# A vision tower on one core: two buffers of gathered tiles in place of four, four of weighed tiles in place of two, and earlier writes of index and corner weights

## The chip, the cores and the metric

The kernel runs on one core of a Trainium2 chip. Five engines work on it side by side, each through its own list of instructions in order, tied together by semaphores: TensorE (PE), VectorE (DVE), ScalarE (ACT), GpSimd (POOL) and SyncE (SP). The metric is the device time of one execution in microseconds (us), the median of several runs. A profile is one more execution, with every instruction's start and length.

## The reference, cut to what matters

32 images of 64 channels and 128 x 128 pixels. For each of 1024 grid points of an image the first stage finds 8 sampling points near it, reads four neighbouring pixels for each of them, weighs the four by the point's position between them, makes keys and values of the result and lets the grid point attend to its 8 samples:

```python
off = (h @ W_o2 + b_o2).reshape(B, Nq, NHEAD, 2) * OFFSET_SCALE
sampling_points = ref[:, :, None, :] + off * scale
sampled = bilinear_sample(feature_map, sampling_points)      # 4 gathered pixels, 4 corner weights
keys = jnp.einsum('bnpc,dc->bnpd', sampled, W_k)
values = jnp.einsum('bnpc,dc->bnpd', sampled, W_v)
...
attn = jax.nn.softmax(scores, axis=-1)
out = jnp.einsum('bnhp,bnphd->bnhd', attn, v).reshape(B, Nq, C)
```

After it come, per image, a mixing layer (a running sum over the 1025 positions, then a gated two-layer network) and a layer of 32 experts of which each position uses one.

## The kernel before, in words

Two images make a pair; 16 pairs run through a pipeline of iterations. In iteration `it` the sampling stage works on pair `it`, the mixing layer ("part 1") on the pair before and the expert layer ("part 2") on the one before that; "q0" and "q1" prepare the sampling points of the two images of the next pair. Iterations 2 to 14 are one loop of instructions, 0, 1 and the last ones stand by themselves.

An iteration has 32 slots. The order of the work within an engine is fixed by tables: for each slot they name the steps of part 1, part 2, q0 and q1, and PE, DVE and ACT each write their share of a slot's steps in the tables' order. The sampling stage has 16 tiles of 128 grid points, 8 of each image. For tile n (in slot 2n):

- POOL gathers it: eight indirect DMAs (L453), one a sample, 128 rows of 1 KB each, into slot n % RING of `gathered`. Before that it waits until tile n - RING has been weighed (`weighted`), and ahead of tiles 0 and 8 also for the image's `index`.
- DVE weighs it (`weigh`, L1025): two multiplications of `gathered` with the corner weights `mix` (in PSUM) into buffer n % 2 of `weighed`. It waits for the eight gathers, for `mix`, and (`points_full`) until PE has read the buffer's last tile.
- PE transposes it (`sample`, L516): 16 transposes of `weighed` that add up the four corners in `points_ps`.
- ACT copies it out of PSUM (`copy_points`, L704) into `sampled_t`; PE then makes keys and values of two tiles (`project`, L528), DVE scores them (`score`, L1037 to L1045) in slots 1, 5, 9, ..., ACT takes the exponentials (L709), and DVE sums up (`attend`, L1053 to L1067) in slots 3, 7, 11, ...

`commit_points` (L1004 to L1013, on DVE) writes one image's gather indices and corner weights out of the points that `sampling_points` left in `corner` and `sides` (slots 15 and 31). `COMMIT_AT` sets its slots: 22 for the next pair's first image, 11 for this pair's second image.

Slot 19 on PE has the centring of the gated network's input (`cenf0`, `cenf1`, L468); ACT reads it (L724, L725), PE forms the variance (`varf0`, `varf1`, slot 20), ACT makes the inverse deviation (L730, L732) and DVE the input (`ffn_input`, L1137).

Of the kernel before, what the change touches and what calls it, by code (L numbers as in the profile page):

```python
# [14 lines left out]
P = 128  # L15
C = 64
# [4 lines left out]
HEADS = 8  # L21
DH = C // HEADS
OFF = 16
PATCH = 4 * C
# [5 lines left out]
EH = 16  # L30
BLOCKS = EXPERTS * EH // P
IMAGE_ROWS = (SIDE - 1) * SIDE
RING = 4
MASKED = 3.0e38
EPS = 1e-5

# [48 lines left out]
}  # L85


COMMIT_AT = (22, 11)

QUERIES_AT = (17, 1)  # L90

# [58 lines left out]
def vit_kernel(nc, pixels, grid, cls, weights, vectors, consts, shape_vectors, out):  # L150
# [40 lines left out]
    with ExitStack() as ctx:  # L191
        def sb(name, shape, dt=F32):
            return ctx.enter_context(nc.sbuf_tensor(name, shape, dt))

        def signal(name, per=1):
            return Signal(ctx.enter_context(nc.semaphore(name)), per)
# [12 lines left out]
        image_base = sb("image_base", [P, 1])  # L209

        gathered = sb("gathered", [P, RING, HEADS * PATCH])
        weighed = sb("weighed", [P, 2, HEADS * PATCH])
        sampled_t = sb("sampled_t", [P, 2, HEADS // 2, P])
        products = sb("products", [P, 2, HEADS, C])
        scores = sb("scores", [P, 2, HEADS, HEADS])
# [58 lines left out]
        folded = signal("folded")  # L274
        slot_gathered = [signal(f"slot_gathered{k}", PAIR_TILES // RING * HEADS * 16) for k in range(RING)]
        tiles_started = signal("tiles_started", PAIR_TILES)
        weighted = signal("weighted", PAIR_TILES)
        points_full = signal("points_full", PAIR_TILES)
# [45 lines left out]
        ident = c_sb[:, C_IDENT, :]  # L324
# [5 lines left out]
        def corners_of(s):  # L330

            return gathered[:, s, :].rearrange("p (j e q c) -> p j e q c", e=2, q=4, c=C)

        def weighed_of(n):

            return weighed[:, n % 2, :].rearrange("p (j q e c) -> p j q e c", q=4, e=2, c=C)

        def fill(eng, it, part, name, *inputs):

# [39 lines left out]
        def samples_in(it):  # L379
            return not isinstance(it, int) or it < pairs  # L380
# [59 lines left out]
        def _(pool):  # L440
            def iteration(it):
                if not samples_in(it):
                    return
                for n in range(PAIR_TILES):
                    if n % TILES == 0:
                        pool.wait_ge(index_ready.sem, index_ready.at(it, n // TILES + 1))

                    pool.wait_ge(weighted.sem, weighted.at(it, n - RING + 1))

                    pool.sem_inc(tiles_started.sem, 1)  # L450
                    for k in range(HEADS):
                        at = (n % TILES) * HEADS + k
                        pool.indirect_dma_start(  # L453
                            gathered[:, n % RING, k * PATCH:(k + 1) * PATCH], None, pixels,
                            bass.IndirectOffsetOnAxis(ap=index[:, n // TILES, at:at + 1], axis=0),
                        ).then_inc(slot_gathered[n % RING].sem, 16)

# [4 lines left out]
        def _(pe):  # L462
# [46 lines left out]
            def sample(it, n):  # L509

                pe.wait_ge(weighted.sem, weighted.at(it, n + 1))
                pe.wait_ge(points_copied.sem, points_copied.at(it, n))
                for j in range(HEADS // 2):
                    for q in range(4):
                        at = (4 * j + q) * 2 * C
                        mm = pe.matmul(points_ps[:, j * P:(j + 1) * P],  # L516
                                       weighed[:, n % 2, at:at + 2 * C], ident, is_transpose=True,
                                       start=(q == 0), stop=(q == 3))
                mm.then_inc(points_full.sem, 1)

# [102 lines left out]
            def iteration(it):  # L623
                for j in range(SLOTS):
                    if samples_in(it) and j % 2 == 0:
                        sample(it, j // 2)
                    if samples_in(it) and j % 4 == 3:
                        project(it, j // 4)
                    for part, names in stages(it, j):
                        if part == 1:  # L630
                            part1(it, names)
                        elif part == 2:
                            part2(it, names)
                        else:
                            prepare(it, part, names[0])
# [255 lines left out]
        def _(dve):  # L891
# [109 lines left out]
            def commit_points(it, b):  # L1001


                dve.tensor_scalar(index[:, b, :], corner[:, :, 0], image_base[:, 0:1], None,  # L1004
                                  ALU.add).then_inc(index_ready.sem, 1)
                wt = mix[:, b, :, :, :].rearrange("p t h (y x) -> p (t h) y x", y=2)
                for y in range(2):
                    ins = dve.tensor_tensor(wt[:, :, y, :], sides[:, :, :, 0].rearrange("p s n -> p n s"),
                                            sides[:, y, :, 1].unsqueeze(2).broadcast_to([P, TILES * HEADS, 2]),
                                            ALU.mult)  # L1010
                ins.then_inc(mix_ready.sem, 1)
                dve.wait_ge(index_ready.sem, index_ready.at(it, b + 1))
                step(dve.tensor_scalar(image_base[:, :], image_base[:, :], float(IMAGE_ROWS), None, ALU.add))  # L1013


            def weigh(it, n):

                b, t, s = n // TILES, n % TILES, n % RING
                dve.wait_ge(slot_gathered[s].sem, slot_gathered[s].at(it, (n // RING + 1) * HEADS * 16))
                dve.wait_ge(mix_ready.sem, mix_ready.at(it, b + 1))  # L1020
                dve.wait_ge(points_full.sem, points_full.at(it, n - 1))
                g, to = corners_of(s), weighed_of(n)
                wt = mix[:, b, t, :, :].rearrange("p (j e) q -> p j e q", e=2)
                for e in range(2):
                    ins = dve.tensor_tensor(to[:, :, :, e, :], g[:, :, e, :, :],  # L1025
                                            wt[:, :, e, :].unsqueeze(3).broadcast_to([P, HEADS // 2, 4, C]), ALU.mult)
                ins.then_inc(weighted.sem, 1)
# [162 lines left out]
            def iteration(it):  # L1190
# [3 lines left out]
                for j in range(SLOTS):  # L1194
                    if samples_in(it) and j % 2 == 0:
                        weigh(it, j // 2)
# [6 lines left out]
                    for b in range(2):  # L1203
                        if f"q{b}" in parts:
                            for name, stage in (("grid_corners", grid_corners), ("features", features),
                                                ("normalised", normalised), ("gelu", gelu),
                                                ("sampling_points", sampling_points)):
                                if j == vector_at[f"{name}{b}"]:
                                    stage(it, b)
                    if "q0" in parts and j == COMMIT_AT[0]:  # L1210
                        commit_points(it + 1, 0)
                    if samples_in(it) and j == COMMIT_AT[1]:
                        commit_points(it, 1)
# [159 lines left out]
```

## Time and profile before

| | |
|---|---|
| median of 3 runs | 4010.7 us (3996.26 to 4027.18) |
| the profiled execution | 4025.44 us, of which its span is 4023.1 us |
| PE busy | 2607.0 us (65%) |
| DVE busy | 2364.5 us (59%) |
| POOL busy | 2119.5 us (53%), nearly all of it in 2048 gathers |
| ACT busy | 1348.2 us (34%) |
| mean granted clock of TensorE | 0.808 |

Busy time is the time in which an engine runs an instruction. A row of a timeline shows an instruction's start, its length, engine and line, what it writes and reads, and in brackets how long its engine had been idle and whose semaphore ended that; "remote" stands for a semaphore whose sender the view does not find, "issue" for a start that no wait explains. PE's starts are measured, the ends of its matmuls modelled.

### The profile page before, as it was taken

What the parts mean: (1) busy time and instruction counts of PE and PEld (TensorE: products, weight loads), DVE (VectorE), ACT (ScalarE), POOL (GpSimd) and SP (SyncE); (2) the same over time, 40 slices, a digit from 0 to 9 for tenths busy, and PEclk for the clock granted to TensorE, in tenths of its full rate; (3) what the DMA queues carried; (4) which work ended last, traced back from release to release, by engine and by line L of the source; (5) the groups of instructions that cost most, each with busy time, mean ns of one, the idle gap of its engine ahead of it and who ended that gap; (6) DMA issues with size and microseconds to landing.
All of it is one profiled execution on the core that took longest, in us unless ns stands there. A gap on an engine that the chain in (4) does not pass through costs nothing.

```text
span 4023.1 us, 33400 instructions
## 1 busy us (share of the span) xinstructions
PE 2607.0 (65%) x10424; PEld 1669.4 (41%) x10424; DVE 2364.5 (59%) x3124; ACT 1348.2 (34%) x2326; POOL 2119.5 (53%) x2052
## 2 busy tenths in 40 slices
PE   2557557575666757557674766758557675766688
PEld 2334334353434535344443534535334453433443
DVE  3646557565556747557564656747556574655671
ACT  1324223342323424223342423324223342423364
POOL 4464655556465554656455466545646556365600
PEclk6778778787778878778787878878778886878899
DMA  4232222223222232322223233222322223122200
GB/s 129 70 95 69 89 79 78 81 74 96 66 83 85 72 94 68 94 83 77 79 73 95 65 87 91 73 81 73 95 77 79 82 74 96 60 83 76 82 16 11
DMA packets 139082, 314.68 MB, mean 78 GB/s; under 512 B 68896, under 2 KB 69152, under 8 KB 134816
## 3 DMA queue, kind: packets, MB, share of 16 engines
q0 software_dynamic: 98304, 268.57, 23.1%
q1 hardware_dynamic: 40736, 45.58, 3.7%
q8 instruction: 23, 0.38, 0.0%
q14 instruction: 19, 0.16, 0.0%
HBM read 305.62 MB, written 8.40 MB: 78 GB/s over the span
## 4 chain that ended last, share of the span: by engine, by line
another core or an unknown queue 37%; DVE 30%; PE 14%; issue 11%; ACT 8%; DVEq 0%; DMA 0%; ACTq 0%; SPq 0%
DVE weighed L1025 7%; PE points_ps L516 4%; DVE scores L1060 3%; PE work_ps L468 3%; PE work_ps L497 3%; DVE scores L1040 2%; DVE products L1037 2%; DVE products L1053 2%; PE kv_ps L528 1%; DVE state_p L1098 1%; ACT rs L725 1%; PE work_ps L576 1%; DVE state_q L1095 1%; DVE state_o L1085 1%
## 5 line engine op out<-in xcount | busy, mean ns | idle before, releaser
L453 POOL DMA_INDIRECT gathered<-pixels,index x2048 | 2119.3, 1035 | 1720.0 <-issue 618.6
L516 PE MATMUL points_ps<-c_sb,weighed 128*128 128x128 f32 x4096 | 579.4, 303 | 172.0 <-DVE weighed L1025 140.2
L516 PEld LDWEIGHTS points_ps<-c_sb,weighed 128*128 128x128 f32 x4096 | 538.5, 159 | 283.2 <-DVE weighed L1025 177.6
L1025 DVE TENSOR_TENSOR weighed<-gathered,mix 128x1024 f32<-128x1024 f32 x512 | 600.6, 1215 | 13.4 <-issue 6.9
L528 PE MATMUL kv_ps<-kv_sb,sampled_t 128*128 128x256 f32 x2048 | 503.9, 401 | 140.8 <-issue 83.0
L704 ACT ACTIVATE sampled_t<-points_ps 128x512 f32<-128x512 f32 x256 | 152.9, 597 | 1266.0 <-remote 768.7
L528 PEld LDWEIGHTS kv_ps<-kv_sb,sampled_t 128*128 128x128 f32 x2048 | 404.6, 202 | 237.9 <-issue 114.5
L1037 DVE TENSOR_TENSOR products<-kv_ps,queries 128x1024 f32<-128x1024 f32 x128 | 156.1, 1219 | 412.4 <-remote 325.0
L1053 DVE TENSOR_TENSOR products<-kv_ps,probs 128x1024 f32<-128x1024 f32 x128 | 156.1, 1220 | 357.9 <-ACT probs L709 344.5
L468 PE MATMUL work_ps<-hn,w_sb 128*128 128x512 f32 x544 | 311.6, 694 | 83.6 <-issue 57.6
L606 PE MATMUL work_ps<-nm,w_sb 128*128 128x512 f32 x544 | 282.7, 601 | 5.6 <-DVE xm L1188 1.7
L491 PE MATMUL work_ps<-c_sb,grid_px 128*128 128x128 f32 x256 | 61.6, 389 | 323.9 <-ACT rs L730 243.2
L1060 DVE TENSOR_REDUCE scores<-products 128x128 f32<-128x1024 f32 x128 | 246.3, 1924 | 0.0
L613 PE MATMUL work_ps<-moe_hidden,w_sb 128*128 128x512 f32 x544 | 239.6, 593 | 0.0
L468 PE MATMUL work_ps<-rs,c_sb 128*128 128x512 f32 x136 | 100.9, 836 | 211.1 <-issue 131.6
L832 ACT ACTIVATE moe_hidden<-work_ps,v_sb 128x512 f32<-128x512 f32 x272 | 186.7, 687 | 122.7 <-PE work_ps L607 117.7
L1137 DVE TENSOR_TENSOR hn<-xc,rs 128x512 f32<-128x512 f32 x34 | 23.5, 693 | 330.1 <-ACT rs L732 330.1
L576 PE MATMUL work_ps<-wide,w_sb 128*128 128x512 f32 x272 | 151.6, 710 | 74.9 <-DVE rs L1148 65.3
L468 PEld LDWEIGHTS work_ps<-hn,w_sb 128*128 128x128 f32 x544 | 102.4, 214 | 215.0 <-issue 130.1
L491 PEld LDWEIGHTS work_ps<-c_sb,grid_px 128*128 128x128 f32 x256 | 40.9, 196 | 358.4 <-issue 328.6
L769 ACT ACTIVATE wide<-work_ps,fold 128x512 f32<-128x512 f32 x136 | 90.1, 684 | 271.5 <-remote 223.1
L497 PE MATMUL work_ps<-w_sb,grid_t 128*128 128x128 f32 x512 | 115.0, 416 | 84.6 <-ACT grid_t L670 82.3
(168 smaller groups left out, 3386.3 us busy)
## 6 DMA issues: line engine op xcount, KB each, us to landing
grid_px<-grid SPq DMA_DIRECT2D x32, 1024.0 KB
gathered<-pixels,index POOLq DMA_INDIRECT x2048
out<-rm SPq DMA_DIRECT2D x32, 256.0 KB
w_sb<-weights SPq DMA_DIRECT2D x1, 2176.0 KB, 7.7
moe_hidden<-consts SPq DMA_DIRECT2D x1, 512.0 KB, 8.4
attended<-cls SPq DMA_DIRECT2D x1, 512.0 KB, 12.0
c_sb<-consts SPq DMA_DIRECT2D x1, 192.0 KB, 8.4
s_sb<-shape_vectors SPq DMA_DIRECT2D x1, 96.0 KB, 8.5
```

Of the source, the lines that this page charges most:

```text
L453: pool.indirect_dma_start(gathered[:, n % RING, k * PATCH:(k + 1) * PATCH], None, pixels, bass.IndirectOffsetOnAxis(ap=index[:, n // TILES ...
L468: pe.matmul(bank, lhsT, rhs, start=True, stop=True).then_inc(filled_now, 1)
L497: mm = pe.matmul(bank[:, t * P:(t + 1) * P], grid_t[:, 4 * h + t, :], w(W_QO), start=True, stop=True)
L516: mm = pe.matmul(points_ps[:, j * P:(j + 1) * P], weighed[:, n % 2, at:at + 2 * C], ident, is_transpose=True, start=(q == 0), stop=(q == 3))
L528: mm = pe.matmul(kv_ps[:, 2 * (n % 2) + j // 2, (j % 2) * 2 * P:(j % 2 + 1) * 2 * P], sampled_t[:, n % 2, j, :], kv_sb[:, :], start=True, ...
L576: mm = pe.matmul(bank, w(W_DN + k), hidden[:, 4 * h + k, :], start=(k == 0), stop=(k == 3))
L606: pe.matmul(bank, w(W_MU + k), nm[:, cols(h)], start=True, stop=False)
L613: mm = pe.matmul(bank, w(W_MD + k), moe_hidden[:, k, :], start=False, stop=(k == 2 * BLOCKS - 1))
L1025: ins = dve.tensor_tensor(to[:, :, :, e, :], g[:, :, e, :, :], wt[:, :, e, :].unsqueeze(3).broadcast_to([P, HEADS // 2, 4, C]), ALU.mult)
L1037: step(dve.tensor_tensor(products[:, :, :, :], kv[:, :, 0:C].rearrange("p (t k) n -> p t k n", t=2), queries[:, b, t:t + 2, :].unsqueeze(2 ...
L1053: dve.tensor_tensor(products[:, :, :, :].rearrange("p t k (h d) -> p (t k) h d", h=HEADS), kv[:, :, C:2 * C].rearrange("p k (h d) -> p k h ...
L1060: mark(dve.tensor_reduce(scores[:, :, :, :].rearrange("p t k h -> p t (k h)"), products[:, :, :, :].rearrange("p t k c -> p t c k"), AX_X, ...
```

## The change

`gathered` has two slots in place of four: POOL may gather tile n as soon as tile n - 2 is weighed (before: n - 4). `weighed` has four buffers in place of two: DVE may weigh tile n when PE has transposed tile n - 4 (before: n - 2). Both arrays together take as much memory as before. `commit_points` moves from slot 22 to 18 (next pair's first image) and from slot 11 to 2 (this pair's second image).

```diff
-RING = 4
+RING = 2
+WEIGHED = 4
...
-COMMIT_AT = (22, 11)
+COMMIT_AT = (18, 2)
...
-        weighed = sb("weighed", [P, 2, HEADS * PATCH])
+        weighed = sb("weighed", [P, WEIGHED, HEADS * PATCH])
...
-            return weighed[:, n % 2, :].rearrange("p (j q e c) -> p j q e c", q=4, e=2, c=C)
+            return weighed[:, n % WEIGHED, :].rearrange("p (j q e c) -> p j q e c", q=4, e=2, c=C)
...
-                                       weighed[:, n % 2, at:at + 2 * C], ident, is_transpose=True,
+                                       weighed[:, n % WEIGHED, at:at + 2 * C], ident, is_transpose=True,
...
-                dve.wait_ge(points_full.sem, points_full.at(it, n - 1))
+                dve.wait_ge(points_full.sem, points_full.at(it, n - WEIGHED + 1))
```

The diff adds a line near the top, so every line below it has a number higher by one in the changed kernel.

On DVE in the loop, before, the second image's commit (L1004 to L1013) stands in slot 11, behind an `attend` (L1053 to L1067) and ahead of the weighing of tile 6:

```order
L1053 TENSOR_TENSOR products<-kv_ps,probs 128x1024
L1057 TENSOR_REDUCE prob_sum<-probs 128x16
L1060 TENSOR_REDUCE scores<-products 128x128
L1063 RECIPROCAL prob_sum<-prob_sum 128x16
L1067 TENSOR_TENSOR attended<-scores,prob_sum 128x2x64
L1004 TENSOR_SCALAR index<-corner,image_base 128x64
L1008 TENSOR_TENSOR mix<-sides 128x64x2 x2
L1013 TENSOR_SCALAR image_base<-image_base 128x1
L1021 REGISTER_ALU
L1025 TENSOR_TENSOR weighed<-gathered,mix 128x16x64 x2
```

In the changed kernel it stands in slot 2, behind the weighing of tile 1 and the grid's corners (L953, L955):

```order
L1026 TENSOR_TENSOR weighed<-gathered,mix 128x16x64 x2
L950 ISA
L953 TENSOR_TENSOR grid_px<-grid_px,s_sb 128x2048
L955 TENSOR_TENSOR grid_px<-grid_px 128x8x128
L1005 TENSOR_SCALAR index<-corner,image_base 128x64
L1009 TENSOR_TENSOR mix<-sides 128x64x2 x2
L1013 REGISTER_ALU
L1014 TENSOR_SCALAR image_base<-image_base 128x1
```

It has moved ahead by nine slots; the weighing of tile 6 now follows its `attend` directly.

The next pair's first image was committed on DVE in slot 22, behind the weighing of tile 11 and ahead of the gated network's input (L1137):

```order
L1045 TENSOR_TENSOR scores<-scores,top 128x128
L1025 TENSOR_TENSOR weighed<-gathered,mix 128x16x64 x2
L1004 TENSOR_SCALAR index<-corner,image_base 128x64
L1008 TENSOR_TENSOR mix<-sides 128x64x2 x2
L1013 TENSOR_SCALAR image_base<-image_base 128x1
L1137 TENSOR_TENSOR hn<-xc,rs 128x512 x2
```

In the changed kernel that is slot 18, behind the weighing of tile 9 and ahead of an `attend` (L1054) and of tile 10:

```order
L1046 TENSOR_TENSOR scores<-scores,top 128x128
L1026 TENSOR_TENSOR weighed<-gathered,mix 128x16x64 x2
L1005 TENSOR_SCALAR index<-corner,image_base 128x64
L1009 TENSOR_TENSOR mix<-sides 128x64x2 x2
L1014 TENSOR_SCALAR image_base<-image_base 128x1
L1053 REGISTER_ALU
L1054 TENSOR_TENSOR products<-kv_ps,probs 128x1024
```

Two weighings, of tiles 10 and 11, now come after this commit that came before it.

## Rows read from the trace of the kernel before

**Rows 1.** The page: the span and the weighing's group (busy, mean ns, idle before it).

```profile
span 4023.1 us, 33400 instructions
...
L1025 DVE TENSOR_TENSOR weighed<-gathered,mix 128x1024 f32<-128x1024 f32 x512 | 600.6, 1215 | 13.4 <-issue 6.9
```

**Rows 2.** Waits: engine, line, releaser, us in total, times, longest.

```profile
POOL gathered L453 <- DVE weighed L1025: 568.4, 93, 21.3
POOL gathered L453 <- DVE index L1004: 532.9, 17, 37.0
...
ACT sampled_t L704 <- remote: 768.7, 70, 38.8
...
DVE hn L1137 <- ACT rs L732: 330.1, 31, 29.4
```

**Rows 3.** Windows: length, busy us and count of PE, PEld, DVE, ACT, POOL; clock, DMA, GB/s.

```profile
1081.00:1111.00 30.00, 27.31 (x124) 19.27 (x125) 22.77 (x35) 18.03 (x34) 0.00 (x0) 0.88 0.11 35
1111.00:1157.00 46.00, 41.52 (x159) 24.98 (x159) 41.66 (x48) 19.00 (x28) 36.33 (x32) 0.96 0.31 87
1157.00:1204.00 47.00, 13.70 (x47) 8.10 (x45) 13.29 (x18) 2.77 (x5) 32.23 (x33) 0.64 0.32 93
```

**Rows 4.** Timeline of PE: start, length, line, count.

```profile
1155.85 1.91 PE L516 MATMUL points_ps<-c_sb,weighed 128*128 128x128 f32 x16
...
1171.97 1.91 PE L516 MATMUL points_ps<-c_sb,weighed 128*128 128x128 f32 x16
```

**Rows 5.** Timeline of ACT: the copies of tiles 8, 9 and 10.

```profile
1146.41 0.60 ACT L704 ACTIVATE sampled_t<-points_ps 128x512 f32<-128x512 f32 x1 [4.89 <-PE points_ps L516]
...
1166.16 0.60 ACT L704 ACTIVATE sampled_t<-points_ps 128x512 f32<-128x512 f32 x1 [13.35 <-remote]
...
1204.09 0.60 ACT L704 ACTIVATE sampled_t<-points_ps 128x512 f32<-128x512 f32 x1 [15.07 <-remote]
```

**Rows 6.** Timeline of POOL: a run's first gather, a slowed one, its last.

```profile
1111.22 0.95 POOL L453 DMA_INDIRECT gathered<-pixels,index  x1 [33.55 <-DVE index L1004]
...
1161.24 2.62 POOL L453 DMA_INDIRECT gathered<-pixels,index  x1 [0.31 <-issue]
...
1198.04 0.95 POOL L453 DMA_INDIRECT gathered<-pixels,index  x1 [0.31 <-issue]
```

**Rows 7.** Another run's last gather on POOL, and ACT's copies behind two runs.

```profile
1076.72 0.95 POOL L453 DMA_INDIRECT gathered<-pixels,index  x1 [0.30 <-issue]
...
1081.63 0.60 ACT L704 ACTIVATE sampled_t<-points_ps 128x512 f32<-128x512 f32 x1 [9.44 <-remote]
...
2402.36 0.60 ACT L704 ACTIVATE sampled_t<-points_ps 128x512 f32<-128x512 f32 x1 [19.95 <-remote]
```

**Rows 8.** Timeline of DVE: weighings of tiles 0, 2, 4, 6, 9, 10, 11; neighbours.

```profile
1032.48 2.35 DVE L1025 TENSOR_TENSOR weighed<-gathered,mix 128x1024 f32<-128x1024 f32 x2
...
1048.57 2.35 DVE L1025 TENSOR_TENSOR weighed<-gathered,mix 128x1024 f32<-128x1024 f32 x2
...
1093.60 2.35 DVE L1025 TENSOR_TENSOR weighed<-gathered,mix 128x1024 f32<-128x1024 f32 x2
...
1110.97 2.35 DVE L1025 TENSOR_TENSOR weighed<-gathered,mix 128x1024 f32<-128x1024 f32 x2
...
1151.87 2.35 DVE L1025 TENSOR_TENSOR weighed<-gathered,mix 128x1024 f32<-128x1024 f32 x2
...
1158.50 2.34 DVE L1025 TENSOR_TENSOR weighed<-gathered,mix 128x1024 f32<-128x1024 f32 x2
...
1178.84 1.22 DVE L1037 TENSOR_TENSOR products<-kv_ps,queries 128x1024 f32<-128x1024 f32 x1 [14.53 <-remote]
...
1181.98 2.34 DVE L1025 TENSOR_TENSOR weighed<-gathered,mix 128x1024 f32<-128x1024 f32 x2
1184.24 0.24 DVE L1004 TENSOR_SCALAR index<-corner,image_base 128x64 int32<-128x64 f32 x1
...
1184.86 0.14 DVE L1013 TENSOR_SCALAR image_base<-image_base 128x1 f32<-128x1 f32 x1
```

## The prediction

> **What bounds the kernel now.** The page comes first: no engine is near its limit, so the time goes into waits. The view of waits, read next, is where to look: ACT sits 768.7 us before the copy of the transposed tile (L704), "remote", in 70 waits; DVE sits 330.1 us before the gated network's input (L1137), 31 waits, two an iteration, so some 21 us in each [rows 2]. POOL sits 532.9 us for an index (17 times, so once an iteration and some 31 us each) and 568.4 us for a weighing [rows 2].
>
> Then the windows of one iteration of the loop, 243 us long. Between 1081 and 1111 us POOL does nothing and PE is busy for 27.3 of 30 us. Between 1111 and 1157 POOL gathers, PE is busy for 41.5 of 46 us and DVE for 41.7. Between 1157 and 1204 POOL gathers as before, but PE is busy for only 13.7 of 47 us, DVE for 13.3, ACT for 2.8 [rows 3]. That stretch is the loss. The timelines tell what it waits for. The transposes of tile 9 end, as modelled, at 1155.85 + 1.91 = 1157.76 [rows 4]; ACT, idle, copies them at 1166.16 [rows 5], 8.4 us late. Those of tile 10 end at 1173.88 [rows 4], and the copy starts at 1204.09 [rows 5], 30.2 us late. Tile 8's copy, at 1146.41, came on time and the view names PE as its releaser [rows 5]. So PE's results, or the news of them, come late, and all engines but POOL stand still.
>
> What ends the wait? POOL's run of gathers that began at 1111.22 ends at 1198.04 + 0.95 = 1198.99 [rows 6], and the copy follows 5.1 us later. The run that ended at 1076.72 + 0.95 = 1077.67 is followed, 4.0 us later, by a copy at 1081.63 for which ACT had sat 9.44 us [rows 7]. Another iteration has the same wait, 19.95 us at 2402.36 [rows 7]. While DVE is busy, POOL's gathers are slowed (36.33 us for 32 in the second window, 1.14 each, against 32.23 for 33, 0.98 each, in the third [rows 3]) and PE's results come on time. My reading: when POOL issues gathers without a break for some ten microseconds, PE's results are held back, DVE then has nothing to do, so nothing breaks POOL's run, and all wait until POOL has no further tile it may gather. How far POOL may run then sets the length of the standstill, and that is what RING sets.
>
> **The change, part by part**, for one iteration, with the weighings where they stand now.
>
> *The late run* (the term that decides). Now, tile 8 waits for the index of slot 11 until 1111.22 [rows 6], with four tiles' room open; from there POOL gathers tiles 8 to 15, 64 gathers, allowed by the weighings of tiles 4 to 11. With two slots the weighings of 4 to 11 allow tiles 6 to 13, and the index is no bar (tile 8 needs the weighing of tile 6, in slot 12; the commit stands in slot 2). So POOL starts when tile 4 is weighed, 1093.60 + 2.35 = 1095.95 [rows 8], 15.3 us earlier, and has one tile less to do before it must wait for tile 11's weighing. Tile 11 may start after tile 9's weighing, 1151.87 + 2.35 = 1154.22, and tile 12 after tile 10's, 1160.84 [rows 8], so both follow each other: 16 x 1.25 = 20.0 us (0.95 + 0.30 a gather [rows 6]), and 2.62 - 0.95 = 1.67 us for the one that is slowed [rows 6]: the run ends at about 1176 in place of 1199, and the copy would come 5.1 us behind it, at 1181: 23 us earlier. That is the upper bound. The lower: score and weighing of tile 11 come from 1178.84 to 1184.32 [rows 8], and free tile 13 for POOL; if its 10.0 us hold PE's results up again, they come at 1184.3 + 10.0 + 5.1 = 1199.4, 4.7 us earlier. I take **-16 us**, nearer to the upper end, since POOL's break from 1176 to 1184 is longer than the 4.0 and 5.1 us after which results came out.
>
> *The early stretch.* POOL now gathers from 1096 to 1111, where it was idle and PE ran freely [rows 3]. Nothing, if it goes as between 1111 and 1148; 9.4 us, if it goes as in the wait at 1081.63 [rows 7]. I take **+3**: DVE is busy for 22.8 of 30 us here [rows 3], nearer to the second window than to the third.
>
> *The other runs.* Weighings 12 to 15 and 0 to 3 allow four gathers each time, before and after the change, from the same moments; a run as long follows. 0, bounds -2 to +2.
>
> *Gathers that come too late.* Nothing covers them now but two tiles' time. Tile 2: weighing 0 ends at 1034.83, weighing 2 starts at 1048.57 [rows 8], 13.7 us; eight gathers, one of them slowed, take 11.7, so 2.0 us are left for the landing, which no row shows. Tile 6 has 1110.97 - 1095.95 = 15.0 us [rows 8]. Four tiles (2, 6, 10, 14) are as near. 0 to 4 us, I take **+1**. Who is behind the waiting DVE: PE's transposes, and POOL's next tile but one.
>
> *The commits.* One costs 1184.24 to 1185.00, 0.8 us of DVE [rows 8]. In slot 22 it lay in an idle stretch (DVE then waits 21 us for L1137), in slot 18 it stands ahead of tiles 10 and 11: **+0.8**. From slot 11 to slot 2 it only changes place among busy work. Bounds -0.8 to +1.6.
>
> *Four weighed buffers.* The weighings wait 13.4 us in all, most of it ended by no semaphore [rows 1]: DVE does not wait for PE's transposes, so nothing is gained: 0, at best -0.8 an iteration.
>
> Sum: -16 + 3 + 1 + 0.8 = -11.2 us an iteration; the wait stands in some 15 of 16 iterations (31 waits at L1137 [rows 2]): -168 us. The profiled execution took 4025 us (span 4023.1 [rows 1] and 2.3 around it), so 3857 us; it lies 15 us above the median, so I say **3850 us**. The own range of this case, with the late run at -22 and at -8 and 2 or 6 us of cost, is 3725 to 3995.
>
> **The rivals.**
>
> *No change.* The standstill has another cause, and POOL's run only happens to end near it. Speaks for it: the trace names no releaser ("remote"), and at 1146.41 a copy was on time with POOL 35 us into its run [rows 5, 6]. Against it: two runs that are each followed by the release within 4.0 to 5.1 us [rows 5 to 7]. Then the late run's term is nought and the waits that go from POOL's list were harmless: +1.8 x 15 = +27, 4040 us from the median. The Trainium skill has such a rule: SBUF — State Buffer, section "Who interferes with whom", says that DMA never contends with a compute engine and that PE and ACT never wait on anyone. By that rule the sum would be this rival's; the coincidences speak against it here, but no row names the path.
>
> *Slower.* Place: slots 8 to 13. POOL's run from 1096 is in one piece through PE's expert layer, so results are held back there as they are at 1081.63, and tile 13's gather keeps the late standstill nearly whole: 9.4 - 4.7 + 4 + 0.8 = +9.5 us, x 15 = +143, 4155 us. It decides once the new wait is longer than what the late one loses. For it: the margins of tiles 2 and 6 [rows 8]. Against it: the DVE work of those slots, which slows POOL.
>
> *More is gained.* The break lets all results out and tile 9's 8.4 us go too: -23 - 8.4 + 4 = -27, x 15 = -411, some 3600 us. DVE's wait of 330.1 us [rows 2] is nearly all that the late run costs, so this is the end.
>
> **How the numbers follow.** Forecast 0.60, no change 0.15, slower 0.15, more 0.10. One per cent, which I take as what this measurement can tell, puts the bounds at 3971 and 4051. Faster: 0.53 of the forecast's 0.60 and all of the last, 0.63; same: 0.07 of the forecast, and 0.13 of the second, 0.20; slower: the third, and the rest of the second, 0.17. The range, 3700 to 4070, leaves out most of the slower case and of the largest gain.
>
> **What would show it.** POOL's waits: the index gone, "weighed" larger, no run of 64 gathers. ACT's copy of tile 10 comes within 15 us of its transposes, not 30; DVE's wait at L1137 falls from 330 us to some 100. The weighings wait for gathers by a microsecond or so in tiles 2, 6, 10 and 14. New "remote" waits of ACT in slots 8 to 12 would be the early stretch's cost. I am wrong in the mechanism if PE's results stay late by 30 us though POOL's run ends earlier, and wrong in size if tile 13's gather carries the standstill on.

## The result and the profile after

The changed kernel takes **3745 us** (median of 10 runs, 3737 to 3789), the kernel before 4013 us beside it: a ratio of 0.936, interval 0.932 to 0.939, 268 us less. The ratio is taken from the means of the undisturbed runs, so it is not quite the 0.933 of the medians. The prediction said 3850 us, in a range from 3700 to 4070: the sign and the place were right; its sum was a gain of 168 us, and the gain is 268.

The page of the changed kernel, beside [rows 1]; its fourth part says how much of the chain of work that ended last lies on what.

```profile
span 3740.4 us, 33452 instructions
...
DVE 29%; another core or an unknown queue 27%; PE 19%; issue 12%; ACT 6%; POOL 2%; DMA 1%; DVEq 0%; ACTq 0%; POOLq 0%
...
L1026 DVE TENSOR_TENSOR weighed<-gathered,mix 128x1024 f32<-128x1024 f32 x512 | 600.8, 1215 | 33.9 <-DMA gathered<-pixels,index 27.7
```

The same line of the chain, of the kernel before:

```profile
another core or an unknown queue 37%; DVE 30%; PE 14%; issue 11%; ACT 8%; DVEq 0%; DMA 0%; ACTq 0%; SPq 0%
```

"Another core or an unknown queue" is, on one core, a wait that a semaphore's update ended, with no instruction found that had just made that update: here PE's results that come late. Before, the chain lay 0.37 x 4023.1 = 1489 us on it, now 0.27 x 3740.4 = 1010 us. That is where the time came from: 479 us of such waits left the chain, and work that they had covered took some 200 us of it. The busy time of PE, DVE and ACT hardly changed. TensorE's mean granted clock rose from 0.808 to 0.841, but PE's busy time fell by only 39.5 us (2607.0 to 2567.5), so by that count faster matmuls are a small part of the gain at most.

The waits after (engine, line, releaser, us in total, times, longest; beside [rows 2]):

```profile
POOL gathered L454 <- DVE weighed L1026: 760.6, 115, 20.2
...
ACT sampled_t L705 <- remote: 709.2, 71, 24.3
...
DVE hn L1138 <- ACT rs L733: 87.4, 16, 18.9
...
POOL gathered L454 <- DVE index L1005: 37.2, 1, 37.2
```

POOL's wait for an index is down from 532.9 us to the one of the first iteration, and its wait for a weighing rose from 568.4 to 760.6. ACT's unexplained wait fell by 60 us only, while DVE's wait at the gated network's input fell from 330.1 to 87.4: results still come late nearly as long in all, but more often while another engine has work.

Two iterations show how. The first is one of the four in which tile 10's result still comes very late. Windows (length; busy us and count of PE, PEld, DVE, ACT, POOL; clock, DMA, GB/s), beside [rows 3]:

```profile
1024.00:1086.00 62.00, 54.90 (x214) 32.79 (x212) 55.37 (x67) 25.12 (x37) 48.89 (x44) 0.94 0.31 89
1086.00:1116.00 30.00, 9.79 (x32) 6.01 (x32) 9.41 (x9) 2.90 (x6) 20.38 (x20) 0.72 0.32 92
```

The standing stretch with PE at a third or less lasts 30 us, not 47. The timelines of that stretch (start, us, engine, line, idle before and releaser), POOL first, then DVE, PE and ACT:

```profile
1020.36 0.95 POOL L454 DMA_INDIRECT gathered<-pixels,index  x1 [17.98 <-DVE weighed L1026]
1023.56 0.95 POOL L454 DMA_INDIRECT gathered<-pixels,index  x1 [2.25 <-issue]
...
1086.86 2.77 POOL L454 DMA_INDIRECT gathered<-pixels,index  x1 [0.30 <-DVE weighed L1026]
...
1111.23 0.94 POOL L454 DMA_INDIRECT gathered<-pixels,index  x1 [0.30 <-issue]
1131.35 0.95 POOL L454 DMA_INDIRECT gathered<-pixels,index  x1 [19.18 <-DVE weighed L1026]
```

```profile
1086.52 2.29 DVE L953 TENSOR_TENSOR grid_px<-grid_px,s_sb 128x2048 f32<-128x2048 f32 x1
...
1099.20 2.34 DVE L1026 TENSOR_TENSOR weighed<-gathered,mix 128x1024 f32<-128x1024 f32 x2
```

```profile
1096.80 1.91 PE L517 MATMUL points_ps<-c_sb,weighed 128*128 128x128 f32 x16
...
1090.37 0.60 ACT L705 ACTIVATE sampled_t<-points_ps 128x512 f32<-128x512 f32 x1 [12.67 <-remote]
...
1115.76 0.60 ACT L705 ACTIVATE sampled_t<-points_ps 128x512 f32<-128x512 f32 x1 [15.54 <-remote]
```

POOL's run is still 64 gathers in all but one piece, tiles 6 to 13, from 1020.36 to 1112.17. It starts 59.1 us after the iteration's first copy (at 961.3); before, the run of tiles 8 to 15 started 74.2 us after it (1111.22 and 1037.0). The transposes of tile 10 end, as modelled, at 1098.71 and are copied at 1115.76, 17.1 us late, not 30.2 [rows 4, 5]. DVE's weighing of tile 11 ended at 1101.54, before tile 12's gathers were through, so tile 13 followed without a break: the case that the prediction kept as its lower bound.

Most iterations go another way. Before, tile 10's copy is 28 to 31 us late in 14 of the 16; now it is 17 to 29 us late in four, and less than 10 us in 12. In seven of these 12 POOL's run does break ahead of tile 13, for 9.1 to 9.6 us. One of the seven (POOL, PE, ACT, DVE):

```profile
1537.90 0.95 POOL L454 DMA_INDIRECT gathered<-pixels,index  x1 [0.30 <-issue]
1548.04 1.38 POOL L454 DMA_INDIRECT gathered<-pixels,index  x1 [9.19 <-DVE weighed L1026]
```

```profile
1536.64 1.91 PE L517 MATMUL points_ps<-c_sb,weighed 128*128 128x128 f32 x16
```

```profile
1541.79 0.60 ACT L725 ACTIVATE xc<-work_ps 128x512 f32<-128x512 f32 x1 [11.45 <-remote]
...
1543.72 0.63 ACT L705 ACTIVATE sampled_t<-points_ps 128x512 f32<-128x512 f32 x1
```

```profile
1544.89 2.35 DVE L1026 TENSOR_TENSOR weighed<-gathered,mix 128x1024 f32<-128x1024 f32 x2
```

POOL has to stop at 1538.85, as tile 13 needs the weighing of tile 11. ACT gets PE's next late result at 1541.79, 2.9 us after the stop, and copies tile 10 at 1543.72, 5.2 us after its transposes; DVE then weighs tile 11 until 1547.24, and POOL goes on. This is the break on which the prediction built its late run. The other five of the 12 have no break of that length ahead of tile 13.

### The profile page after: what moved, and what is told of

The parts are those of the page before. It is cut to its first block, busy times and chain, and to the rows that moved or that the text cites. A ratio compares the mean times of both kernels' runs of the same rounds, so it can differ in the third digit from the quotient of the medians.

```text
span 3740.4 us, 33452 instructions
## 1 busy us (share of the span) xinstructions
PE 2567.5 (69%) x10424; PEld 1645.9 (44%) x10424; DVE 2367.6 (63%) x3124; ACT 1344.1 (36%) x2326; POOL 2142.1 (57%) x2052
## 3 DMA queue, kind: packets, MB, share of 16 engines
q0 software_dynamic: 98304, 268.57, 24.9%
## 4 chain that ended last, share of the span: by engine, by line
DVE 29%; another core or an unknown queue 27%; PE 19%; issue 12%; ACT 6%; POOL 2%; DMA 1%; DVEq 0%; ACTq 0%; POOLq 0%
DVE weighed L1026 7%; PE work_ps L469 5%; PE points_ps L517 4%; DVE scores L1061 3%; PE kv_ps L529 3%; DVE scores L1041 2%; DVE products L1038 2%; DVE products L1054 2%; POOL gathered L454 2%; PE work_ps L498 2%; PE work_ps L577 2%; PE work_ps L614 2%; DMA gathered<-pixels,index 1%; DVE state_p L1099 1%
## 5 line engine op out<-in xcount | busy, mean ns | idle before, releaser
L454 POOL DMA_INDIRECT gathered<-pixels,index x2048 | 2141.9, 1046 | 1431.2 <-DVE weighed L1026 760.6
L517 PE MATMUL points_ps<-c_sb,weighed 128*128 128x128 f32 x4096 | 565.0, 298 | 159.7 <-DVE weighed L1026 131.3
L517 PEld LDWEIGHTS points_ps<-c_sb,weighed 128*128 128x128 f32 x4096 | 525.0, 156 | 269.9 <-DVE weighed L1026 167.5
L529 PE MATMUL kv_ps<-kv_sb,sampled_t 128*128 128x256 f32 x2048 | 513.3, 405 | 159.4 <-issue 137.5
L1026 DVE TENSOR_TENSOR weighed<-gathered,mix 128x1024 f32<-128x1024 f32 x512 | 600.8, 1215 | 33.9 <-DMA gathered<-pixels,index 27.7
L1054 DVE TENSOR_TENSOR products<-kv_ps,probs 128x1024 f32<-128x1024 f32 x128 | 156.3, 1221 | 349.5 <-ACT probs L710 306.7
L1061 DVE TENSOR_REDUCE scores<-products 128x128 f32<-128x1024 f32 x128 | 245.7, 1920 | 0.0
L498 PE MATMUL work_ps<-w_sb,grid_t 128*128 128x128 f32 x512 | 99.0, 369 | 138.9 <-ACT grid_t L671 127.6
L614 PEld LDWEIGHTS work_ps<-moe_hidden,w_sb 128*128 128x128 f32 x544 | 103.8, 191 | 131.0 <-issue 131.0
L1041 DVE TENSOR_REDUCE scores<-products 128x128 f32<-128x1024 f32 x128 | 156.2, 1220 | 4.4
L498 PEld LDWEIGHTS work_ps<-w_sb,grid_t 128*128 128x128 f32 x512 | 90.2, 272 | 149.7 <-ACT grid_t L671 135.8
L577 PEld LDWEIGHTS work_ps<-wide,w_sb 128*128 128x128 f32 x272 | 58.2, 225 | 205.6 <-issue 177.2
```

The costliest lines, as they stand in the source:

```text
L454: pool.indirect_dma_start(gathered[:, n % RING, k * PATCH:(k + 1) * PATCH], None, pixels, bass.IndirectOffsetOnAxis(ap=index[:, n // TILES ...
L498: mm = pe.matmul(bank[:, t * P:(t + 1) * P], grid_t[:, 4 * h + t, :], w(W_QO), start=True, stop=True)
L517: mm = pe.matmul(points_ps[:, j * P:(j + 1) * P], weighed[:, n % WEIGHED, at:at + 2 * C], ident, is_transpose=True, start=(q == 0), stop=( ...
L529: mm = pe.matmul(kv_ps[:, 2 * (n % 2) + j // 2, (j % 2) * 2 * P:(j % 2 + 1) * 2 * P], sampled_t[:, n % 2, j, :], kv_sb[:, :], start=True, ...
L577: mm = pe.matmul(bank, w(W_DN + k), hidden[:, 4 * h + k, :], start=(k == 0), stop=(k == 3))
L614: mm = pe.matmul(bank, w(W_MD + k), moe_hidden[:, k, :], start=False, stop=(k == 2 * BLOCKS - 1))
```

## The experiments

The times below are medians; the kernel before took 4010.9 to 4015.4 us in the three batches. "Bar" is POOL's wait for the second half's index.

### The parts of the change

**ring_alone**: the kernel before, with

```diff
-RING = 4
+RING = 2
```

> Two slots of gathered tiles alone; two weighed buffers and the commits in slots 22 and 11 as before. Theory of the early start: what counts is that POOL no longer waits 31 us for the index of tile 8; with two slots tile 8 waits for the weighing of tile 6 in slot 12, after the commit of slot 11, so the index is no bar here either: 3745 us (3700 to 3800), as the whole change. Theory of the room: POOL may run two tiles less far: the same 3745. Theory that the four weighed buffers did it: 4010.

Measured: **3702.5 us**, ratio 0.924 [0.918, 0.930]. One edit does all of it, and more.

**commits_alone**: the kernel before, with

```diff
-COMMIT_AT = (22, 11)
+COMMIT_AT = (18, 2)
```

> The commits in slots 18 and 2 alone; four slots of gathered tiles and two weighed buffers as before. Theory of the early start: the index is there when tile 4 is weighed, so the gathers that the weighings of tiles 4 to 11 allow begin some 15 us earlier and run as in the whole change, however many slots there are: 3745 us (3700 to 3800). Theory of the room, which is the one of my prediction: POOL still runs four tiles ahead, so the standstill keeps its length: 4010 (3950 to 4050).

Measured: **3765.9 us**, ratio 0.944 [0.937, 0.951]. With all four slots kept, an earlier index brings 245 of the 268 us. So the number of slots alone does not set the length of the standstill, as the prediction had it; when the run starts counts as much. Here it starts some 15 us earlier than before, and POOL comes to tile 15, which with four slots needs the weighing of tile 11, before that is done: in 15 of the 16 iterations the run breaks there, for 8.4 to 10.2 us, and tile 10's copy is at most 7.8 us late. One of them (POOL, then ACT, 3.1 us after POOL's stop at 1107.38):

```profile
1106.43 0.95 POOL L453 DMA_INDIRECT gathered<-pixels,index  x1 [0.30 <-issue]
1116.70 0.95 POOL L453 DMA_INDIRECT gathered<-pixels,index  x1 [9.32 <-DVE weighed L1025]
```

```profile
1110.45 0.60 ACT L724 ACTIVATE xc<-work_ps 128x512 f32<-128x512 f32 x1 [10.03 <-remote]
```

What both edits have in common is in their waits, of ring_alone first and then of commits_alone: the bar is gone but for a first time.

```profile
POOL gathered L453 <- DVE weighed L1025: 703.4, 136, 19.5
...
POOL gathered L453 <- DVE index L1004: 36.2, 2, 35.9
```

```profile
POOL gathered L453 <- DVE weighed L1025: 768.7, 130, 22.5
...
POOL gathered L453 <- DVE index L1004: 36.1, 1, 36.1
```

**index_bar_back**: the change, with the second commit late again:

```diff
-COMMIT_AT = (18, 2)
+COMMIT_AT = (18, 14)
```

> The whole change, but the second image's commit in slot 14 in place of 2, so that with two slots tile 8 waits for the index again, from the weighing of tile 6 (slot 12) to slot 14, some 13 us. Theory of the early start: more than half of the 15 us is lost again, 3850 to 3950 us, and POOL's wait for the index is back with some 150 to 250 us in all. Theory of the room: the room is unchanged, 3745 (3720 to 3790).

Measured: **3839.4 us**, ratio 0.960 [0.954, 0.966]; POOL waits 219.7 us for an index again. Neither theory's range holds it. The bar costs 94 us of the 268: it is a part of the gain, not all of it. With two slots POOL also stops for weighings, for 706.7 us in all against 568.4 before; that this is the rest was not shown.

**ring_and_commits**: the kernel before with both of the first two edits, so the change without its four weighed buffers.

> The change without its four buffers of weighed tiles: two slots of gathered tiles, two of weighed tiles, commits in slots 18 and 2. It asks why two slots alone (3702.5 us) are faster than the whole change (3745 us). Theory E (the commit moves cost the difference once the ring is short): 3735 to 3760. Rival F (the four weighed buffers cost it, by letting DVE weigh ahead and POOL's runs grow): 3690 to 3715.

Measured: **3812.6 us**, ratio 0.950 [0.946, 0.954]. Neither theory's range holds it.

**ring_and_weighed**: the change with its commits in slots 22 and 11 as before.

```diff
-COMMIT_AT = (18, 2)
+COMMIT_AT = (22, 11)
```

> The change without its commit moves: two slots of gathered tiles, four buffers of weighed tiles, commits in slots 22 and 11 as before. Beside ring_alone (3702.5 us), ring_and_commits (3812.6) and the whole change (3745) it fills the square. Theory M (the four weighed buffers are worth the same with either commits, some 67 us): 3620 to 3655 us. Rival N (they only make good what the early commits cost, and are worth nothing without them): 3685 to 3720 us.

Measured: **3796.3 us**, ratio 0.946 [0.935, 0.957]. Again outside both. With two slots, the square is:

| | commits in 22 and 11 | in 18 and 2 |
|---|---|---|
| two weighed buffers | 3702.5 | 3812.6 |
| four weighed buffers | 3796.3 | 3745.1 |

Four buffers cost 94 us with the late commits, where the four runs of ring_and_weighed themselves lie 58 us apart (3772.7 to 3830.4), and save 68 with the early ones. Nothing here adds up edit by edit. All four lie 200 to 310 us below the kernel before; which of them is best was not explained by these runs. Four slots with four weighed buffers were not tried.

### Is it POOL's gathers that hold PE's results?

These kernels leave the instructions of PE, ACT and DVE as they are in the kernel they are made from. They only make POOL pause.

**pause_each_tile**: the kernel before, where POOL waits ahead of each tile until the gathers of the tile before have landed:

```diff
+                    m = n - 1
+                    pool.wait_ge(slot_gathered[m % RING].sem, slot_gathered[m % RING].at(it, (m // RING + 1) * HEADS * 16))
                     pool.sem_inc(tiles_started.sem, 1)
```

> The kernel before, but POOL waits, ahead of each tile's gathers, for the landing of the tile before, a pause of about 2 us after every eight gathers; all else as before, POOL has more to wait for and the gathers come later. Theory that an unbroken run of gathers holds PE's results back: each pause lets them out, the wait at tile 10 falls from 30 us to under 15, the time to 3650 to 3850 us. Theory that PE's results are late for another reason: no gain, or 1 to 2% slower by the 32 us an iteration that POOL loses, 4010 to 4090.

Measured: **3550.0 us**, ratio 0.886 [0.882, 0.891]; ACT's unexplained wait is 108.6 us in place of 768.7. The time is 100 us below the range that the theory of the unbroken run had given. The cause lies with the way POOL's gathers follow each other.

**change_and_pause**: the same two lines in the changed kernel.

> The whole change, and the pause of pause_each_tile on top of it. Theory A (the change gains only by shortening or breaking POOL's unbroken runs): with the runs broken anyway, nothing of its 268 us is left, and it stands at pause_each_tile's 3550 us, 3500 to 3600. Rival C (the earlier start of the second half's gathers is worth something by itself): 3300 to 3450. Rival D (with two slots each late gather is waited for at once, since POOL fills the whole time): 3620 to 3800.

Measured: **3575.0 us**, ratio 0.890 [0.887, 0.892], 0.7% above pause_each_tile. Of the change's 268 us nothing is left once POOL is slowed, as it would be if the change gained by the late results alone. POOL waits for no weighing in either of the two kernels, so it may cover a small gain elsewhere.

**rest_each_tile**: POOL does a piece of its own work ahead of each tile, and waits for no landing:

```diff
                     pool.sem_inc(tiles_started.sem, 1)
+                    pool.memset(rest[:, :], 0.0).then_inc(rested.sem, 1)
+                    pool.wait_ge(rested.sem, rested.at(it, n + 1))
+                    pool.sem_inc(paused.sem, 1)
```

> The kernel before, with a short piece of POOL's own work (a memset of 128x256, which POOL itself waits for) ahead of each tile's eight gathers; no landing is waited for. Theory A (it is POOL's unbroken issuing of gathers that holds PE's results back): a short break does as well as the pause for the landing, and costs less of POOL's time: 3300 to 3600 us. Rival B (results come only once the transfers on their way have landed; the pause worked because it waited for that): a rest that is shorter than a landing lets nothing out, and the time stays at 3950 to 4080 us.

Measured: **3765.1 us**, ratio 0.939 [0.934, 0.944], between the two theories; ACT's unexplained wait did not fall, it is 841.8 us. One break of 1.15 us a tile does not do what the pause for the landing did, though the time is 250 us below the kernel before.

**pause_every_second**: as pause_each_tile, ahead of every second tile only (the two lines stand under `if n % 2 == 0:`).

> The kernel before, where POOL waits for the landing of the tile before only ahead of every second tile, so that 16 gathers follow each other in place of 8. Theory A (a result is held until the run in which it falls ends, so it waits the longer the longer runs are): the pauses cost half, some 320 us of POOL's time, but results are held up to 16 to 20 us: 3550 to 3800, ACT's remote waits between the 108.6 us of pause_each_tile and the 768.7 of before. Rival G (any pause now and then is enough, and the rest is POOL's own time): 3300 to 3450.

Measured: **3771.6 us**, ratio 0.939 [0.935, 0.944], in theory A's range; but the 936.1 us of unexplained waits are above the 768.7 that it had as their upper end. The timelines (POOL, then PE, then ACT) correct its picture that a result comes out when the run ends:

```profile
1113.46 0.94 POOL L456 DMA_INDIRECT gathered<-pixels,index  x1 [2.60 <-issue]
...
1135.75 0.94 POOL L456 DMA_INDIRECT gathered<-pixels,index  x1 [2.59 <-DMA gathered<-pixels,index]
...
1146.99 0.95 POOL L456 DMA_INDIRECT gathered<-pixels,index  x1 [0.30 <-issue]
```

```profile
1123.29 1.91 PE L519 MATMUL points_ps<-c_sb,weighed 128*128 128x128 f32 x16
...
1147.66 0.60 ACT L707 ACTIVATE sampled_t<-points_ps 128x512 f32<-128x512 f32 x1 [23.08 <-remote]
```

The transposes end, as modelled, at 1125.20. POOL stops for 2.59 us up to 1135.75, with all it had issued landed, and the result does not come; it comes at 1147.66, in the middle of the next run. So the landing does not decide, and a stop of 2.59 us was not enough. The stops behind which results came out were longer, and the result came 2.9 us (the change), 3.1 us (commits_alone) and 4.0 and 5.1 us (before) behind POOL's last gather.

**rest_three**, **rest_two** and **rest_each_half**: the three lines of rest_each_tile three times or twice in a row ahead of each tile, or once ahead of every four gathers.

> The kernel before, with three of rest_each_tile's rests in a row ahead of each tile's gathers: POOL is silent for some 2.8 us, as long as the 2.5 us of pause_each_tile, and again no landing is waited for. Theory H (what holds PE's results is the number of gathers that POOL issues in ten or twenty microseconds, and a break helps by lowering it): as pause_each_tile, 3500 to 3620 us, with ACT's remote waits under 200 us. Rival L (the wait for the landing is what lets results out): 3700 to 4000 us, remote waits as in rest_each_tile's 841.8 us.

> The kernel before, with two rests in a row ahead of each tile's gathers, about 11.7 us a tile in one break of 2 us. Theory H: 3400 to 3650 us, as rest_each_half; if the number of gathers is already low enough, it is faster than pause_each_tile's 3550 us, since POOL pays less. Rival K: 3450 to 3600 us, and rest_each_half clearly slower.

> The kernel before, with one rest ahead of every four gathers: by the duration of the gathers and rests about 11.7 us a tile, in breaks of 1.15 us. It is to be read beside rest_two, which has the same 11.7 us a tile in one break of 2 us. Theory H (the number of gathers in a time decides): the two within 1.5% of each other, both between 3400 and 3650 us. Rival K (a break must last some 2 us to let anything out): this one 60 us or more slower than rest_two, 3650 to 3800 us.

Measured: rest_three **3450.9 us**, ratio 0.861 [0.854, 0.867]; rest_two **3508.8 us**, 0.876 [0.868, 0.884]; rest_each_half **3391.0 us**, 0.846 [0.840, 0.852]. No landing is waited for in any of them, so rival L falls; and the kernel with the shortest breaks is the fastest, so rival K falls. Theory H's sizes missed too: rest_three came out below its range, rest_each_half just below, and rest_two and rest_each_half lie 3.4% apart, not within 1.5%. ACT's unexplained waits, in this order:

```profile
ACT sampled_t L716 <- remote: 109.7, 30, 6.4
```

```profile
ACT sampled_t L713 <- remote: 836.7, 113, 20.6
```

```profile
ACT sampled_t L711 <- remote: 24.4, 9, 6.6
```

The expectation had put rest_two and rest_each_half at the same 11.7 us a tile. They are not: rests in a row cost less than rests apart. POOL's timeline has the distance from a tile's first gather to the next one's, in stretches where nothing else slowed it; of rest_two, rest_each_half (every second row is a new tile) and rest_three:

```profile
1479.10 0.95 POOL L462 DMA_INDIRECT gathered<-pixels,index  x1 [0.81 <-issue]
...
1490.41 0.95 POOL L462 DMA_INDIRECT gathered<-pixels,index  x1 [0.81 <-issue]
```

```profile
1007.54 0.95 POOL L460 DMA_INDIRECT gathered<-pixels,index  x1 [0.81 <-issue]
1013.38 0.95 POOL L460 DMA_INDIRECT gathered<-pixels,index  x1 [0.81 <-issue]
1019.22 0.95 POOL L460 DMA_INDIRECT gathered<-pixels,index  x1 [0.81 <-issue]
```

```profile
1039.28 0.95 POOL L465 DMA_INDIRECT gathered<-pixels,index  x1 [0.81 <-POOL rest L460]
...
1051.05 0.95 POOL L465 DMA_INDIRECT gathered<-pixels,index  x1 [0.81 <-issue]
```

And of pause_each_tile and rest_each_tile:

```profile
892.70 0.94 POOL L455 DMA_INDIRECT gathered<-pixels,index  x1 [2.56 <-DMA gathered<-pixels,index]
...
904.89 0.94 POOL L455 DMA_INDIRECT gathered<-pixels,index  x1 [2.49 <-issue]
```

```profile
910.38 0.95 POOL L459 DMA_INDIRECT gathered<-pixels,index  x1 [0.82 <-issue]
...
921.22 0.95 POOL L459 DMA_INDIRECT gathered<-pixels,index  x1 [0.81 <-issue]
```

All in one table, by the least time POOL takes for a tile of eight gathers (8 x 1.25 us before, from [rows 6]; pause_every_second is half of 1135.75 - 1113.46):

| kernel | us a tile | ACT's unexplained waits, us | time, us |
|---|---|---|---|
| before | 10.0 | 768.7 | 4013 |
| rest_each_tile | 10.84 | 841.8 | 3765 |
| pause_every_second | 11.15 | 936.1 | 3772 |
| rest_two | 11.31 | 836.7 | 3509 |
| rest_each_half | 11.68 | 24.4 | 3391 |
| rest_three | 11.77 | 109.7 | 3451 |
| pause_each_tile | 12.19 | 108.6 | 3550 |

There is a step between 11.31 and 11.68 us a tile: above it, late results all but vanish, with breaks of 1.15 us as with longer ones, with a landing waited for or not. rest_two and rest_three differ in the length of one break a tile alone and lie on either side; rest_three and rest_each_half spread their breaks differently, have nearly the same time a tile and lie on the same side. That speaks for POOL's rate as what decides; no kernel here has two breaks a tile and a time below the step, so how the breaks are spread is not quite excluded. Past the step the time rises with POOL's time for a tile. Below it the time falls though ACT's waits don't: what counts is how much of them lies on the chain. Of rest_two it is 23%, 0.23 x 3493.4 = 803 us, against 1489 before. The chains of rest_two and of rest_each_half; on the latter nothing unexplained is left, and it lies on POOL, the new bound.

```profile
PE 25%; another core or an unknown queue 23%; DVE 19%; issue 15%; POOL 9%; ACT 8%; DMA 0%; ACTq 0%; DVEq 0%; SPq 0%; POOLq 0%
```

```profile
POOL 61%; issue 32%; PE 3%; DVE 1%; ACT 1%; POOLq 1%; DMA 0%; SPq 0%; DVEq 0%; ACTq 0%
```

rest_each_half is 9.5% faster than the change (3391 to 3745) and the best kernel of the study.

## Why the prediction was right, and where it missed

*What bounds the kernel.* Right in the place and the engine: PE's results come late while POOL gathers at full speed, and the three kernels that slow POOL past the step take 460 to 620 us away. Wrong in two points. The engines do not always wait "until POOL has no further tile it may gather": results also come out in the middle of a run (pause_every_second). And the length of the standstill is not only "what RING sets": the start of the run sets it as much (commits_alone, four slots, 245 us). The sentence on DVE fits the pauses: beside a busy DVE POOL took 46.0 / 32 x 8 = 11.5 us a tile [rows 3], close to where late results vanish. That this is why results came on time there was not tested.

*The terms.* ACT copies 256 tiles in each kernel; from the starts of these copies, the mean time from one tile's copy to a later one's, over iterations 1 to 14, is, in us:

| kernel | 1 to 2 | 2 to 4 | 4 to 8 | 8 to 10 | 10 to 12 | 13 to 14 | the rest | iteration |
|---|---|---|---|---|---|---|---|---|
| before | 39.3 | 18.3 | 46.3 | 57.7 | 16.7 | 29.9 | 31.9 | 240.2 |
| the change | 33.8 | 21.3 | 46.0 | 35.5 | 24.4 | 22.2 | 37.8 | 220.9 |
| commits_alone | 39.2 | 18.0 | 45.3 | 36.2 | 27.2 | 16.3 | 39.3 | 221.4 |

- *The late run*, predicted -16, bounds -23 and -4.7: tiles 8 to 10 lose 22.2 us and tiles 10 to 12 give back 7.7, together -14.5. The size was right, and so was the way in seven of the 16 iterations: POOL's run breaks ahead of tile 13 for 9.1 to 9.6 us, where the prediction had 8 (1176 to 1184), and tile 10's copy is at most 7.1 us late. In the four with a copy 17 to 29 us late the run goes on unbroken, as in the lower bound. The prediction took one number between its bounds and did not foresee that iterations fall on either side; that the mean is so near to it is in part luck.
- *The early stretch*, predicted +3: tiles 4 to 8 take 46.3 and 46.0 us. **A term that failed**: the stretch cost nothing. In the window from 1024 to 1086 POOL takes 48.89 us for 44 gathers, 1.11 each, beside a DVE that is busy for 55 of 62 us, and PE for as much.
- *The other runs*, predicted 0, bounds -2 to +2: **the other term that failed, and the larger.** Tiles 1 to 2 and 13 to 14 take 5.5 and 7.7 us less, and 2 to 4 and the rest give 3.0 and 5.9 back: -4.3 in all. The prediction counted how many gathers each weighing lets through, found four each time, and concluded that the runs stay as long. Runs as long, at other moments, held results for another time; why they held less was not tested.
- *Gathers that come too late*, predicted +1: the weighings' idle time rose from 13.4 to 33.9 us, 1.3 an iteration. Right.
- *The commits*, +0.8, and *four weighed buffers*, 0: as DVE's own time not contradicted, but the square shows that each moves the whole by 50 to 110 us, in either direction, by where the gathers then fall. The prediction's reason, that DVE doesn't wait for PE's transposes, was true, but it put no bound on that.

The sum was -11.2 us an iteration and is 220.9 - 240.2 = -19.3. Of the 8.1 us between them, 4.3 are the other runs and 3.3 the early stretch; what the last three terms cost lies within these stretches and can't be told apart. A slip beside it: 168 us off the median of 4010.7 gives 3843, and the prediction wrote 3850.

*The signs that were to show it.* The index wait is gone, the weighing wait is larger, L1137's wait fell to 87.4 where some 100 was said, the weighings wait a microsecond or so for gathers (27.7 us in all). "No run of 64 gathers" fails in six of the 16 iterations, as at 1020.36. "Tile 10 within 15 us" holds in 12.

*The rivals.* No change: its mechanism is excluded, since ACT's 768.7 us of unexplained waits fell to 24.4 when POOL alone was slowed. The Trainium skill's rule that this rival leaned on (SBUF — State Buffer, section "Who interferes with whom") is that DMA never contends with a compute engine and that PE and ACT never wait on anyone. The rule is about SBUF's ports, and no run here says where PE's results are held; taken as a forecast of this kernel's time, it is contradicted by the same 768.7 and 24.4 us. A DVE instruction did slow a gather: the one at 1086.86 took 2.77 us in place of 0.95, beside L953's 2.29 us, which has two inputs in SBUF. By the Trainium skill, in the same section, a DVE instruction with two inputs in SBUF contends with a GpSimd instruction that reads SBUF; the trace agrees.

It was not ACT itself that was late either, by want of its next instruction for example. In the kernel before, 56 copies started over 3 us after their transposes with ACT idle; for 55 of them the trace has the update of the awaited semaphore within 0.1 us ahead of the start, and it has no packet of an instruction queue between 1000 and 3300 us. The news of PE's results came late.

Slower: no stretch of 4 to 8 took longer. More gained (3600 us): the change didn't reach it. That this was the end was wrong: the pauses went past it, to 3391 us.

**What stays open.** On which path PE's results wait, and why some 0.7 gathers a microsecond (8 / 11.31 = 0.71 against 8 / 11.68 = 0.68) should be the step, no trace shows; nor which of gathers, bytes or packets would count, since each gather here has the same. Why the four kernels with two slots differ by 110 us was not settled either.

## What to carry to other kernels

When several engines stand still at once and the profile names no releaser, look at what another queue is doing at full speed just then, and slow that queue alone: one line of pause tells a cause from a coincidence. An engine that runs ahead of need can cost more than one that is paced: here, a rest of POOL ahead of every four gathers was worth more than either buffer's new size. Look at every iteration before one is taken as the pattern: the one shown first above is one of four of its kind in 16. And a change that gains by where things fall, not by less work, need not add up from its parts; measure the whole, and distrust a term of nought that rests on "the same number as before".

## What the runs showed of the hardware

Eight gathers of 131 KB (268.57 MB in 2048) issued every 10.0 to 11.31 us went with PE's results held back, in the kernel before by 28 to 31 us at tile 10 of most iterations; every 11.68 us or more, they all but weren't. The step lies within 0.4 us a tile, some 3% of POOL's speed, in this kernel. With gathers at full rate a result can outlast a pause: one was held for 22.5 us, across 2.59 us in which POOL was silent and all its gathers had landed. In two stops of 9.2 and 9.3 us the next late result came 2.9 and 3.1 us behind POOL's last gather. A gather of 0.95 us took 2.77 us beside a DVE instruction of 2.29 us with two inputs in SBUF.
